# A channel pitch of 65536 + 1088 values in DRAM, another order of the hidden tensor, and a store on another queue

### What is the reference?

```python
x = x + L0(_gn(x))   # window attention (16x16 windows, step 14), then the MLP below
x = x + L1(_gn(x))   # clustering in 32x32 blocks
# the MLP at the end of L0, x2 being the attention's output:
y = _layernorm(tok2, norm2_w, norm2_b)
y = _gelu(y @ fc1_w + fc1_b)                     # 96 -> 192 channels
dw = conv5x5_depthwise(ymap, dw_w)               # zero padded by 2
dw = _gelu(dw + dw_b[None, :, None, None])
y = y + dw
tok2 = y @ fc2_w + fc2_b + tok2                  # 192 -> 96 channels
```

### What does the change do?

The diff has three parts. In y_normed, attended and x1 a channel starts 65536 + 1088 values after the one before (266,496 B in place of 262,144 B); the loads and stores of these tensors are as they were. In hidden the strip comes ahead of phase and row: the expand stage's stores have runs of 4 x 132 values (2112 B) in place of 132 (528 B), and the convolution's load has, on each partition, nine runs of 132 values in place of one of 9 x 132 (4752 B). The convolution's stores are issued by ScalarE, after its activation, in place of SyncE.

```diff
+ROWPAD = 1088
...
-        hid6 = e.hid.rearrange("(g c) s r k n -> g c s r k n", g=G)
+        hid6 = e.hid.rearrange("(g c) k s r n -> g c k s (r n)", g=G)
...
-                            sp.dma_start(hid6[g, :, :, r:r + RW, k, :],
-                                         hid[:, o, g].rearrange("c s r b w -> c s r (b w)")).then_inc(stored[o], 16)
+                            sp.dma_start(hid6[g, :, k, :, r * B * PW:(r + RW) * B * PW],
+                                         hid[:, o, g].rearrange("c s r b w -> c s (r b w)")).then_inc(stored[o], 16)
...
-        hid3 = e.hid.rearrange("m s r k n -> m (s r) (k n)")
+        hid3 = e.hid.rearrange("m k s r n -> m (s r) k n")
...
-                    sp.dma_start(hin[:, m].rearrange("p k b w -> p (k b w)"), hid3[bass.ds(c, 1)].squeeze(0)).then_inc(loaded[m], 16)
+                    sp.dma_start(hin[:, m].rearrange("p k b w -> p k (b w)"), hid3[bass.ds(c, 1)].squeeze(0)).then_inc(loaded[m], 16)
...
-                if has(t - 1):
-                    o = (m - 1) % U
-                    after(sp, added, 2, t)
-                    sp.dma_start(z3[bass.ds(t - 1, 1)].squeeze(0), z[:, o].rearrange("p k b w -> p k (b w)")).then_inc(stored[o], 16)
...
+                if has(t - 1):
+                    o = (m - 1) % U
+                    after(act, added, 2, t)
+                    nc.scalar.dma_start(z3[bass.ds(t - 1, 1)].squeeze(0), z[:, o].rearrange("p k b w -> p k (b w)")).then_inc(stored[o], 16)
...
-    e.y = dram("y_normed", (B, C, HW))
-    e.attn = dram("attended", (B, C, HW))
-    e.hid = dram("hidden", (MLP, PH, RS, NS, B * PW))
+    e.y = dram("y_normed", (B, C, HW + ROWPAD))[:, :, 0:HW]
+    e.attn = dram("attended", (B, C, HW + ROWPAD))[:, :, 0:HW]
+    e.hid = dram("hidden", (MLP, NS, PH, RS, B * PW))
...
-    e.x1 = dram("x1", (B, C, HW))
+    e.x1 = dram("x1", (B, C, HW + ROWPAD))[:, :, 0:HW]
```

More of the change, by code:

```diff
@@ L1119, in step @@
                                              [[PH, RS], [TQ * PH, 2], [1, RS * PH]])).then_inc(loaded[m], 16)
-                if has(t - 1):
-                    o = (m - 1) % U
-                    after(sp, added, 2, t)
-                    sp.dma_start(z3[bass.ds(t - 1, 1)].squeeze(0), z[:, o].rearrange("p k b w -> p k (b w)")).then_inc(stored[o], 16)
-            pipeline(sp, MLP, U, U, 1, step)
-            for m in range(U):
-                sp.wait_ge(stored[m], 16 * (MLP // U))
+            pipeline(sp, MLP, U, U, 0, step)
         @block.gpsimd
@@ L1157, in step @@
             def step(t, m, has):
[L1158 to L1163, removed]
+                if has(t):
+                    after(act, added, 2, t - 1)
+                    after(act, c_mm, 1, t, 1)
+                    act.nop().then_inc(e.passed, 1)
+                    bias_c = bias[:, t:t + 1] if isinstance(t, int) else bias[:, bass.ds(t, 1)]
+                    nc.scalar.activation(d[:, m % 2], ps[:, m % 2, :, 0:JN * NO], ACT.Gelu, bias=bias_c).then_inc(c_act, 1)
+                if has(t - 1):
+                    o = (m - 1) % U
+                    after(act, added, 2, t)
+                    nc.scalar.dma_start(z3[bass.ds(t - 1, 1)].squeeze(0), z[:, o].rearrange("p k b w -> p k (b w)")).then_inc(stored[o], 16)
+            pipeline(act, MLP, U, 0, 1, step)
+            for m in range(U):
+                act.wait_ge(stored[m], 16 * (MLP // U))
         @block.vector
```

### Where does the old version spend its time?

One profiled execution on the slowest core, in us unless ns is written; L12 is line 12 of the kernel. 1 busy time (PEld: TensorE's weight loads), 2 busy tenths in 40 slices (PEclk: granted clock), 3 DMA queues, 4 the chain that ended last, 5 costly groups with the idle time before them and its releaser, 6 DMA issues. The chain is left out here.

```text
span 9714.1 us, 166508 instructions
## 1 busy us (share of the span) xinstructions
PE 8491.1 (87%) x47619; PEld 4250.7 (44%) x47619; DVE 6046.7 (62%) x11587; ACT 5531.9 (57%) x8674; POOL 1820.9 (19%) x2460
## 2 busy tenths in 40 slices
PE   2979999999999999996888879986766999989998
PEld 1325555555555555552322335542222555545554
DVE  6347777777777777774344446653334777757776
ACT  2976777777777777775888842221112444434444
POOL 0002333333333333332000012223332000000000
PEclk9989999999999999998999999997777999989999
DMA  7653333333333333323888889999997011111110
GB/s 270 201 173 94 115 108 101 103 113 110 102 101 113 114 101 102 109 96 99 197 197 192 197 228 306 307 290 274 285 273 208 26 52 52 39 39 52 52 52 26
DMA packets 1072225, 1376.88 MB, mean 142 GB/s; under 512 B 120994, under 2 KB 892258, under 8 KB 1053346
## 3 DMA queue, kind: packets, MB, share of 16 engines
q1 hardware_dynamic: 1029216, 1263.12, 45.2%
q0 software_dynamic: 30672, 110.12, 4.2%
q10 hardware_dynamic: 12274, 2.96, 0.1%
HBM read 655.98 MB, written 432.93 MB: 112 GB/s over the span
## 5 line engine op out<-in xcount | busy, mean ns | idle before, releaser
L665 DVE TENSOR_REDUCE at_mx<-at_psS 128x2 f32<-128x512 f32 x2888 | 1895.7, 688 | 378.7 <-PE at_psS L487 309.1
L588 ACT ACTIVATE at_pr<-at_psT 128x1024 f32<-128x1024 f32 x1444 | 1439.1, 1022 | 516.6 <-PE at_psT L497 516.6
L487 PE MATMUL at_psS<-at_ks,at_qs 96*128 96x256 bf16 x5776 | 997.9, 274 | 5.4 <-DMA at_ks<-at_parts 3.0
L497 PE MATMUL at_psT<-at_qs,at_ks 98*128 98x256 bf16 x5776 | 873.9, 273 | 97.4 <-DMA at_qs<-at_nmt 97.4
L1263 PE MATMUL ct_ps<-ct_zin,ct_w 96*96 96x512 f32 x1024 | 627.1, 781 | 291.2 <-DVE ct_out L1302 252.4
L1146 PE MATMUL cv_ps<-cv_hin,cv_band 128*128 128x390 f32 x2304 | 779.6, 496 | 87.5 <-POOL cv_band L1134 79.6
L487 PEld LDWEIGHTS at_psS<-at_ks,at_qs 96*128 96x128 bf16 x5776 | 506.5, 98 | 626.9 <-DVE at_mx L665 359.3
L509 PE MATMUL at_psO<-at_pr,at_vs 128*32 128x256 f32 x11552 | 773.0, 385 | 2.1 <-ACT at_pr L588 2.1
L1177 DVE TENSOR_TENSOR cv_z<-cv_d,cv_hin 64x1152 f32<-64x1152 f32 x384 | 539.4, 1405 | 315.5 <-ACT cv_d L1162 309.5
L497 PEld LDWEIGHTS at_psT<-at_qs,at_ks 98*128 98x128 bf16 x5776 | 522.4, 97 | 339.4 <-issue 281.5
L1146 PEld LDWEIGHTS cv_ps<-cv_hin,cv_band 128*128 128x128 f32 x2304 | 427.8, 190 | 439.6 <-POOL cv_band L1134 71.2
(11 more groups left out here) (205 smaller groups left out, 14842.4 us busy)
## 6 DMA issues: line engine op xcount, KB each, us to landing
at_qs<-at_parts SPq DMA_DIRECT2D x2166, 64.0 KB, 2.5
at_ks<-at_parts SPq DMA_DIRECT2D x2166, 64.0 KB, 2.5
hidden<-ex_hid SPq DMA_DIRECT2D x144, 792.0 KB, 9.6
cv_hin<-hidden SPq DMA_DIRECT2D x192, 594.0 KB, 4.8
hidden_sum<-cv_z SPq DMA_DIRECT2D x192, 576.0 KB, 4.4
ct_zin<-hidden_sum SPq DMA_DIRECT2D x126, 768.0 KB, 15.7
at_ys<-y_normed POOLq DMA_DIRECT2D x152, 384.0 KB, 5.0
stats_xin<-x SPq DMA_DIRECT2D x24, 2048.0 KB, 7.1
```

The costliest lines, as they stand in the source:

```text
L487: mm = nc.tensor.matmul(psS[:, u % 2, (h % 2) * TOK:(h % 2 + 1) * TOK], qs[0:KQ, m, h, b * TOK + nt * P:b * TOK + nt * P + P], ks[0:KQ, m, ...
L497: mm = nc.tensor.matmul(psT[:, u % 2, h % 2, kt * TOK:(kt + 1) * TOK], ks[0:KM, m, h, b * TOK + kt * P:b * TOK + kt * P + P], qs[0:KM, m, ...
L588: nc.scalar.activation(pr[:, u].rearrange("p h k n -> p h (k n)"), psT[:, u % 2, :, :], ACT.Exp).then_inc(t_exp, 1)
L665: nc.vector.tensor_reduce(mx[:, 2 * hp:2 * hp + 2, b * 2 + nt], psS[:, u % 2, :].rearrange("p (h k) -> p h k", h=2), AX.X, ALU.max).then_i ...
```

### How fast was the old version?

| what | number |
| --- | --- |
| median of three runs | 9771.81 us |
| profiled execution: its own time | 9715.73 us |
| profiled execution: span | 9714.1 us |
| TensorE busy | 8491.1 us (87%) |
| VectorE busy | 6046.7 us (62%) |
| ScalarE busy | 5531.9 us (57%) |
| GpSimd busy | 1820.9 us (19%) |
| moved by DMA | 1376.88 MB, mean 142 GB/s |

### What happened to the run time?

Run time stayed within half a per cent, down by 0.47%.

The kernel after the change takes 9709.92 us (median of 13 runs, 9699.65 to 9729.82), the kernel before 9763.69 us (13 runs beside them, 9729.11 to 9785.35). The ratio is 0.9953 with a 95% interval of 0.9942 to 0.9964: about 46 us faster by the ratio (the medians are 54 us apart), where 75 us slower was forecast.

What follows compares the result with a forecast made beforehand. The prediction took the contract and convolution stages as bound by transfers and the expand stage as paced by ScalarE. Its terms, 170 - 85 - 10, made 75 us more: 9840 us, with 9640 to 10030 us expected.

Steps and rivals of the forecast that it cites:

- the price of the short loads: Convolution: 1152 load runs of 528 B at 37 ns take 43 us in place of 28, 170 us more in all.
- the engines as a ceiling: Convolution: bound by transfers at a DMA share of 0.99, so it can gain 70 us at most.
- The store's move: Convolution: stores on ScalarE's queue free issue time, but the engines stay full; no gain was counted.
- The contract stage: Bound by transfers; the new pitch speeds the padded parts, 1.3 us a step times 64, 85 us less.
- The expand stage: Paced by ScalarE (995 of 1168 us), it hardly gains from longer stores; 10 us less.
- three terms, 170 - 85 - 10: Convolution 170 us more, contract stage 85 us less, expand stage 10 us less; together 75 us more.

### Why was the prediction wrong?

**The main cause.** The 46 us come from the order of the hidden tensor in DRAM together with the second queue, and not from the channel pitch. With these two and the old pitch the kernel ran at 0.9964 of its time before; with the pitch alone it ran at 1.0023. The new order makes the expand stage some 30 us shorter (1101 to 1104 us in three kernels with it, 1128 to 1135 in three with the old order): its loads came late because they stood behind stores of 528 B runs in SyncE's queue, and with nothing but these loads moved to another queue the kernel before gained as much (0.9967). Left by itself the new order makes the convolution 20 to 28 us longer (869 us, where three kernels with the old order and the stores on SyncE's queue took 841 to 849), and the whole kernel gained only 0.12%. The convolution's stores on ScalarE's queue take this back (838 us), though alone they changed nothing in the kernel's time (1.0000).

**The step that failed: the price of the short loads, and the engines as a ceiling.** The prediction put 170 us on the convolution: 128 load runs of 4752 B become 1152 of 528 B, which was to raise their engine time from 28 to 43 us a step, and the DMA engines were taken as full at a share of 0.99. The store's move was dismissed because "the engines stay full". Both halves failed. On one queue the engine time of a step rose from 70.1 us (841 x 1.00 x 16 / 192) to 77.5 us (869 x 1.07 x 16 / 192): 7.4 us, where 15 were assumed. The packets in the traces show the price itself: a run of 4752 B took 231.7 ns on average before (29.7 us a step), and one of 528 B 30.7 ns with the new order (35.4 us), not 37. The price was carried over from the expand stage, whose stores of 528 B did take 37.3 ns each.

And a share of 1.0 was no ceiling. As one, even these 7.4 us would have made the stage 89 us longer (7.4 x 192 / 16). It grew by 20 to 28 us on one queue, at a share of 1.07 and 291 GB/s, and not at all on two, at 1.08 and 302 GB/s. The share adds up the time that packets took, and packets can overlap; so 1.0 does not say that all 16 engines were busy all the time, as the section on the profile before has it. What the new order cost on one queue lies with SyncE and its queue: SyncE showed no wait in the middle of the stage, so every DMA that it had to issue counted. With the new order and the stores on ScalarE's queue it was waiting for VectorE again, 117.8 us in a stretch of 700. Whether issuing itself set that pace, or SyncE was held at an issue by what its queue still had to do, is not shown: the four loads of taps of a step took it 2.9 us with the new order alone, and 1.3 us would do at the shortest seen (0.316 us each).

The Trainium skill, "DMA: Bandwidth & Descriptors", section "Issuing engines are not separate DMA queues", says that issuing from several engines only saves time on the sequencer, usually small beside the transfer. The runs are in line with the first half, as what the move brought is time of SyncE (no wait before it, 117.8 us after it). It was not small here: 31 us of 869 with the short loads, though nothing in the kernel's time with the long ones.

**The contract stage.** The prediction took 85 us off, reading the x1 load's 191 GB/s, beside 295 GB/s in the statistics stage, as the cost of channels 256 KB apart. The pitch was not the reason: with channels 266,496 B apart the same load took 16.6 us in place of 16.5. The stage took 913 and 919 us with the pitch, and 896 to 923 us without. Two loads that differ in run, partitions (32 KB on 96, 16 KB on 128) and neighbours say nothing of their pitch alone. The section "Latency and other measured facts" of the same page of the Trainium skill has copies at a row pitch of 512 KiB nearly as fast (207 GB/s) as ones at 4 MiB padded by 4 KiB (214), and slower ones at unpadded pitches of 2 MiB and more. The measurements here are in line with it: at 256 KB, which the page does not list, there was nothing to win.

**The expand stage.** The prediction took it as paced by ScalarE, and 10 us off. That was the right sign and a third of the size: it fell by 24 to 34 us. ScalarE does pace it: it was busy 992 to 994 us in every version. But part of the 134 us in which ScalarE was idle came from loads that were late because they stood behind short stores in one queue. With only the loads moved to GpSimd's queue, and the stores left short, the stage took 1102 us and the kernel 0.9967 of its time, as good as with the new order and the second queue. The wait that named the loads was in the profile before: VectorE idle 500.7 us until the load of attended landed. The prediction did not use it. Its length is no price, though: with the new order it is still 344.9 us, and with the loads on the other queue 0.6 us, and the stage takes 1101 and 1102 us. Most of that wait cost nothing, because ScalarE sets the pace.

So of the three terms, 170 - 85 - 10, the stages gave 3 to 11 us less in the convolution, no change beyond their scatter in the contract stage, and 24 to 34 us less in the expand stage. (75 us on top of 9771.81 are 9847 rather than the 9840 of the forecast, which changes nothing in this.)

**What stays open.** The two stages give 27 to 45 us of the 46 (24 to 34 in the expand stage, 3 to 11 in the convolution); the stages scatter too much from execution to execution to place the rest, the contract stage by 27 us among kernels that leave it as it was. The pitch alone cost 0.23%, but added to the other two parts it did not (0.9953 with it, 0.9964 without, measured on separate occasions, with overlapping intervals). No stage of the traces shows where the cost lay. Nor was it tested why the x1 load lands at 191 GB/s.

### What carries over to other kernels?

Loads that share a queue with stores are only as early as the stores let them be. When an engine waits long for loads, look at what stands ahead of them in the issuing engine's queue; moving the loads to an idle engine's queue is a small test, and it gives the price that the length of the wait does not. Weigh a longer run on one side of a tensor against the shorter run on the other side. Expect a second queue to pay only where the issuing engine shows no waits, and where the next limit leaves room: with 14.3 us of waits and matmuls filling 780 of 841 us, it brought the kernel nothing. A DMA share of 1.0 is not proof that the engines can take no more: ask whether the issuing engine is the one that is behind.

### What was not expected of the hardware?

The DMA share of a stage rose to 1.08 at unchanged bytes per second (302 GB/s). In the convolution a load run of 528 B took an engine 30.7 ns on average and one of 4752 B 231.7 ns, so that cutting the long runs into nine cost 5.7 us of engine time a step. In the expand stage a store run of the same 528 B took 37.3 ns; why it is dearer there was not tested. A granted clock of 0.91 over 100 us did not slow the expand stage, which made as many matmuls there (188) as at 1.00 (189), because ScalarE paced it.
